# A two-block transformer step on eight cores: output projections, second feed-forward products and norms by token tile, stack copies on three DMA queues, residual sums after the turned norm, and a finer order table

## The edit

- The steps `o`, `ff2`, `ls`, `lz`, `ln` and `store` are each made twice, once for a token tile. A product by token tile takes a PSUM bank of its own.
- The transpose `th`, its high part `tc` and its low part `tl` are three steps, as are the low parts `ql`, `kl` and `cl`. The order table has more entries, and its costs and priorities are new.
- Stack copies are steps by part: `skh` (keys, high) on SyncE's queue, `skl` (keys, low) on GpSimd's, `sqh` (queries, high) on ScalarE's, `sql` (queries, low) on SyncE's.
- The residual sum `rs` on GpSimd waits for `tl`, where it waited for the norm or for the output projection.
- Adding epsilon to the variance moves from GpSimd to VectorE.
- Matmuls on warm_in may write a score bank as well as a dense one.

```diff
+SIZES = {"dense": 2, "score": 4, "probs": 2, "turn": 2}
...
+    "o": [("tensor", 0.97), ("wire", 0.2), ("vector", 0.42)],
+    "skh": [("sync", 2.55), ("wire", 2.3)], "skl": [("gpsimd", 1.15), ("wire", 2.8)],
+    "sqh": [("scalar", 1.25), ("wire", 2.3)], "sql": [("sync", 0.63), ("wire", 2.3)],
+    "rows": [("sync", 0.63), ("wire", 2.0)],
+    "ls": [("vector", 0.58)], "lr": [("gpsimd", 0.8)], "lz": [("vector", 0.45)], "ln": [("vector", 0.5)],
     "rs": [("gpsimd", 1.5)],
...
+HELD = [(("ff1",), ("ff2",), TT), (("q",), ("sqh", "sql"), 2), (("k",), ("skh", "skl"), 2)]
...
+         "rows0": ("sql", 0, 1), "x0": ("sql", 0, 1), "x1": ("sql", 0, 1),
+         "ff1_00": ("sql", 0, 1), "ff1_01": ("sql", 0, 1), "ff2_0": ("sn", 0, 0, 1), "rows1": ("pv", 0, 0, 1),
...
     if kind == "rs":
-        return [(("ln", 0, s), ("ln", 1, s), None, ("o", 1, s), ("o", 2, s))[l]] + ([("rx", 0, 0)] if l == 0 else [])
+        return [("tl", TURNED.index(max(l, 2) if l else 0), s)] + ([("rx", 0, 0)] if l == 0 else [])
...
+def tokens(kind, n, s):
+    return [(kind, n, s, t) for t in range(TT)]
+
+
 def ffn(f, s):
-    return [("ff1", f, s, c) for c in range(NF // 2)] + [("ff2", f, s)]
+    return [("ff1", f, s, c) for c in range(NF // 2)] + tokens("ff2", f, s)
 
 
 def norm(n, s, meanwhile=()):
 
-    return [("ls", n, s), ("lr", n, s), *([("lz", n, s)] if n == 1 else []), *meanwhile, ("ln", n, s)]
+    return [*tokens("ls", n, s), ("lr", n, s), *(tokens("lz", n, s) if n == 1 else []), *meanwhile, *tokens("ln", n, s)]
+
+
+def turned(l, s):
+    return [("th", l, s), ("tc", l, s), ("tl", l, s)]
+
+
+def keys(l, s):
+    return [("k", l, s), ("skh", l, s), ("kl", l, s), ("skl", l, s)]
+
+
+def queries(l, s):
+    return [("q", l, s), ("sqh", l, s), ("ql", l, s), ("sql", l, s)]
 
 
 def lane(s):
 
-    return ([("rows", 0, s), ("ct", 0, s), ("stk", 0, s), ("q", 0, s), ("stq", 0, s)] + maxima(0, s)
-            + [("o", 0, s)] + norm(0, s) + [("rs", 0, s), ("th", 0, s)] + ffn(0, s)
-            + norm(1, s) + norm(2, s, [("rs", 1, s)])
-            + [("th", 1, s), ("k", 1, s), ("stk", 1, s), ("q", 1, s), ("stq", 1, s)] + maxima(1, s, [("v", 1, s)])
-            + [("o", 1, s)] + norm(3, s, [("rs", 3, s)])
-            + [("th", 2, s), ("q", 2, s), ("stq", 2, s)] + maxima(2, s)
-            + [("o", 2, s)] + norm(4, s, [("rs", 4, s)]) + [("th", 3, s)] + ffn(1, s) + [("store", 0, s)])
+    return ([("ct", 0, s), ("skh", 0, s), ("rows", 0, s), ("cl", 0, s), ("skl", 0, s)] + queries(0, s) + maxima(0, s)
+            + tokens("o", 0, s) + norm(0, s) + turned(0, s) + [("rs", 0, s)] + ffn(0, s)
+            + norm(1, s) + norm(2, s)
+            + turned(1, s) + [("rs", 1, s)] + keys(1, s) + queries(1, s) + maxima(1, s, [("v", 1, s)])
+            + tokens("o", 1, s) + norm(3, s)
+            + turned(2, s) + [("rs", 3, s)] + queries(2, s) + maxima(2, s)
+            + tokens("o", 2, s) + norm(4, s) + turned(3, s) + [("rs", 4, s)] + ffn(1, s) + [("store", t, s) for t in range(TT)])
...
+            if l == 0 and kind[1] == "k":
+                src, ready = ctxT[:, s], (ctx_hi, ctx_lo)[part]
+                made = ("cl" if part else "ct", 0, s)
+                eng.wait_ge(ready.sem, ready.after(made))
+            else:
+                src, made = (qT if kind[1] == "q" else kT), (kind[1], l, s)
+                eng.wait_ge(evac(made).sem, evac(made).after(made, 0 if part else 1))
+            if kind[1] == "q":
+                for r in ((0, 1), (2,))[part]:
+                    eng.dma_start(q_stack[r::PARTS, s].bitcast(F32), src[:, part].bitcast(F32)
+                                  ).then_inc(q_stacked[kind, s].sem, 16)
+            else:
+                for r in ((0, 2), (1,))[part]:
+                    for h in range(HALVES):
+                        own = HROWS * h
+                        eng.dma_start(k_stack[own + r:own + HROWS:PARTS, s, :, h].bitcast(F32),
+                                      src[own:own + HROWS, part].bitcast(F32)).then_inc(k_stacked[kind, s].sem, 16)
+
...
-                        sp.wait_ge(evac(("ff2", 1, s)).sem, evac(("ff2", 1, s)).after(("ff2", 1, s)))
-                        sp.dma_start(out[s], y[:, s]).then_inc(stored.sem, 16)
-                sp.wait_ge(stored.sem, 16 * LANES)
+                        t, made = l, ("ff2", 1, s, l)
+                        sp.wait_ge(evac(made).sem, evac(made).after(made))
+                        sp.dma_start(out[s][:, t], y[:, s, t]).then_inc(stored.sem, 16)
+                sp.wait_ge(stored.sem, 16 * LANES * TT)
...
+                    elif kind == "skl":
+                        fill_stack(pool, step)
...
-                        pool.wait_ge(stats.sem, stats.after(("ls", l, s)))
-                        nc.gpsimd.tensor_scalar(vare[:, s], mv[:, s, :, 1], EPS, None, ALU.add
-                                                ).then_inc(eps_added.sem, 1)
-                        pool.wait_ge(eps_added.sem, eps_added.after(step))
+                        pool.wait_ge(stats.sem, stats.after(("ls", l, s, TT - 1)))
                         nc.gpsimd.tensor_tensor(rstd[:, s], vare[:, s], minus_half[:], ALU.pow
                                                 ).then_inc(rstd_ready.sem, 1)
                     elif kind == "rs":
 
-                        if l < 2:
-                            pool.wait_ge(ln_done.sem, ln_done.after(("ln", l, s)))
-                        else:
-                            pool.wait_ge(evac(("o", l - 2, s)).sem, evac(("o", l - 2, s)).after(("o", l - 2, s)))
+                        made = ("tl", TURNED.index(max(l, 2) if l else 0), s)
+                        pool.wait_ge(turned_lo.sem, turned_lo.after(made))
                         if l == 0:
                             pool.wait_ge(shifts_summed, 1)
                             for t in range(TT):
...
-                    elif kind in ("stq", "stk"):
-                        fill_stack(act, step, (0,))
+                    elif kind == "sqh":
+                        fill_stack(act, step)
...
-                    elif kind == "th":
-                        dve.wait_ge(ev.sem, ev.after(step, part=1))
+                    elif kind == "tc":
+                        made = ("th", l, s)
+                        dve.wait_ge(evac(made).sem, evac(made).after(made))
                         nc.vector.tensor_copy(hT[:, s, 0], turned[:, s]).then_inc(turned_hi.sem, 1)
-                        dve.wait_ge(turned_hi.sem, turned_hi.after(step))
+                    elif kind == "tl":
+                        dve.wait_ge(turned_hi.sem, turned_hi.after(("tc", l, s)))
                         nc.vector.tensor_tensor(hT[:, s, 1], turned[:, s], hT[:, s, 0].bitcast(F32), ALU.subtract
-                                                ).then_inc(ev.sem, 1)
+                                                ).then_inc(turned_lo.sem, 1)
                     elif kind == "v":
...
-                        nc.vector.tensor_tensor(y[:, s], d, res[:, s], ALU.add).then_inc(ev.sem, 2)
+                        t = step[3]
+                        nc.vector.tensor_tensor(y[:, s, t], d[:, 0], res[:, s, t], ALU.add).then_inc(ev.sem, 2)
                     elif kind == "ls":
 
-                        src = {0: ("o", 0, s), 1: ("ff2", 0, s), 2: ("ln", 1, s), 3: ("o", 1, s),
-                               4: ("o", 2, s)}[l]
+                        t = step[3]
+                        src = (("o", 0, s, t), ("ff2", 0, s, t), ("ln", 1, s, t), ("o", 1, s, t), ("o", 2, s, t))[l]
                         made = ln_done if l == 2 else evac(src)
                         dve.wait_ge(made.sem, made.after(src))
-                        for t in range(TT):
-                            last = nc.vector.bn_stats(st[:, s, t], y[:, s, t])
-                        last.then_inc(stats_part.sem, 1)
-                        left = eps_added.last(step, of_lane(s, "lr"))
-                        if left:
-                            dve.wait_ge(eps_added.sem, left)
+                        nc.vector.bn_stats(st[:, s, t], y[:, s, t]).then_inc(stats_part.sem, 1)
                         dve.wait_ge(stats_part.sem, stats_part.after(step))
-                        for t in range(TT):
-                            last = nc.vector.bn_aggr(mv[:, s, t], st[:, s, t])
-                        last.then_inc(stats.sem, 1)
+                        last = nc.vector.bn_aggr(mv[:, s, t], st[:, s, t])
+                        if t == TT - 1:
+                            last.then_inc(averaged.sem, 1)
+                            left = rstd_ready.last(step, of_lane(s, "lr"))
+                            if left:
+                                dve.wait_ge(rstd_ready.sem, left)
+                            dve.wait_ge(averaged.sem, averaged.after(step))
+                            nc.vector.tensor_scalar(vare[:, s], mv[:, s, :, 1], EPS, None, ALU.add).then_inc(stats.sem, 1)
                     elif kind == "lz":
 
+                        t = step[3]
```

(93 more changed lines are left out.)

370 lines of the change are left out of this document (186 added, 184 removed), and 74 rows, old and new, of tables (AFTER, BONUS).

## The program it belongs to

```python
# layer 0: cross attention (16 heads of 16), then a feed-forward part, both with a residual and a norm
v, k, q = value_heads @ wv, key_heads @ wk, query_heads @ wq        # value = key = ctx, query = x
attn = softmax(where(mask == 0, -1e20, q @ k.T) / sqrt(256))
x = layernorm((attn @ v) @ w_out + b_out + query, g1, beta1)
x = layernorm(relu(x @ w_ff1 + b_ff1) @ w_ff2 + b_ff2 + x, g2, beta2)
# layer 1: pre-norm self attention, cross attention on ctx, feed-forward
h = _layernorm(x, ln1_g, ln1_b); x = x + _mha(h, h, h, ..., tgt_mask)
h = _layernorm(x, ln2_g, ln2_b); x = x + _mha(h, ctx, ctx, ..., None)
h = _layernorm(x, ln3_g, ln3_b)
return x + relu(h @ ff_w1 + ff_b1) @ ff_w2 + ff_b2
```

## The kernel as it stood

| what | value |
|---|---|
| median of 3 runs | 255.04 us |
| profiled execution: its own time | 254.99 us |
| profiled execution: span of the slowest core | 251.7 us |
| spans of the 8 cores | 244.6 to 251.7 us |
| PE busy | 223.7 us (89%) |
| of it matmuls on warm_in | 40.4 us (121 matmuls) |
| DVE busy | 150.7 us (60%) |
| ACT busy | 90.1 us (36%) |
| POOL busy | 77.5 us (31%) |
| PE idle until a DMA into q_stack landed | 7.6 us in 3 waits, the longest 5.0 us |

### Its profile

One profiled execution on the slowest core, in us unless ns is written; L12 is line 12 of the kernel. 1 busy time (PEld: TensorE's weight loads), 2 busy tenths in 40 slices (PEclk: granted clock), 3 DMA queues, 4 the chain that ended last, 5 costly groups with the idle time before them and its releaser, 6 DMA issues. The chain is left out here.

```text
span 251.7 us, 3874 instructions; the slowest of 8 cores (244.6 to 251.7 us)
## 1 busy us (share of the span) xinstructions
PE 223.7 (89%) x1444; PEld 155.7 (62%) x1444; DVE 150.7 (60%) x304; ACT 90.1 (36%) x182; POOL 77.5 (31%) x130
## 2 busy tenths in 40 slices
PE   5889479979899969679979999997999999899994
PEld 2334245647588959355646757765745666588973
DVE  7449366985732742846987485467998946551101
ACT  5231403766340330111116434741233495431320
POOL 8032429462967386596000002003000003030000
PEclk9799958999999999959999999999999999999999
DMA  5686774370001402813900000405230000000101
GB/s 136 197 256 164 186 264 169 88 222 1 10 0 13 175 3 86 270 60 88 304 30 4 5 5 16 115 8 188 65 128 5 3 4 3 0 0 3 42 0 42
DMA packets 11666, 21.11 MB, mean 84 GB/s; under 512 B 1564, under 2 KB 6636, under 8 KB 11392
## 3 DMA queue, kind: packets, MB, share of 16 engines
q1 hardware_dynamic: 7504, 9.38, 12.2%
q0 software_dynamic: 2096, 9.11, 11.9%
q10 hardware_dynamic: 2048, 2.38, 3.3%
HBM read 10.45 MB, written 0.52 MB: 44 GB/s over the span
## 5 line engine op out<-in xcount | busy, mean ns | idle before, releaser
L1005 DVE TENSOR_REDUCE m_tok<-score_ps 128x2 f32<-128x512 f32 x96 | 59.2, 685 | 18.1 <-PE score_ps L1143 18.0
L924 ACT ACTIVATE probs<-score_ps 128x512 f32<-128x512 f32 x96 | 50.3, 605 | 49.9 <-PE score_ps L1148 49.4
L1143 PE MATMUL score_ps<-k_stack,q_stack 128*128 128x512 f32 x96 | 44.6, 528 | 8.0 <-DMA q_stack<-qT 7.6
L1155 PE MATMUL dense_ps<-warm_in 128*128 128x512 bf16 x121 | 40.4, 434 | 2.2 <-DVE warm_in L930 1.0
L1148 PE MATMUL score_ps<-q_stack,k_stack 128*128 128x256 f32 x192 | 41.1, 334 | 0.4
L812 POOL TENSOR_SCALAR vare<-mv 128x2 f32<-128x2 f32 x10 | 2.2, 219 | 113.7 <-DVE mv L1066 113.7
L1148 PEld LDWEIGHTS score_ps<-q_stack,k_stack 128*128 128x128 f32 x192 | 30.4, 191 | 8.4 <-ACT probs L924 2.6
L1051 DVE TENSOR_TENSOR y<-dense_ps,res 128x512 f32<-128x512 f32 x10 | 6.9, 692 | 40.4 <-PE dense_ps L1274 28.3
L1143 PEld LDWEIGHTS score_ps<-k_stack,q_stack 128*128 128x128 f32 x96 | 18.9, 203 | 16.3 <-issue 8.7
L1274 PE MATMUL dense_ps<-ff_w,hid 128*128 128x256 f32 x128 | 28.4, 380 | 0.4 <-ACT hid L912 0.4
L1274 PEld LDWEIGHTS dense_ps<-ff_w,hid 128*128 128x128 f32 x128 | 24.2, 190 | 4.2 <-issue 0.8
(11 more groups left out here) (93 smaller groups left out, 254.1 us busy)
## 6 DMA issues: line engine op xcount, KB each, us to landing
q_stack<-qT SPq DMA_DIRECT2D x14, 256.0 KB, 2.5
k_stack<-kT SPq DMA_DIRECT2D x24, 128.0 KB, 2.4
ff_w<-in_ff POOLq DMA_DIRECT2D x4, 512.0 KB, 7.2
ff_w<-in_ff POOLq DMA_DIRECT2D x2, 1024.0 KB, 7.1
ff_w<-in_qkv POOLq DMA_DIRECT2D x2, 768.0 KB, 6.5
k_stack<-ctxT ACTq DMA_DIRECT2D x8, 128.0 KB, 3.8
row<-in_rows POOLq DMA_DIRECT2D x2, 512.0 KB, 7.0
q_stack<-qT ACTq DMA_DIRECT2D x4, 256.0 KB, 3.3
```

Source lines behind the costliest of these rows:

```text
L924: nc.scalar.activation(probs[:, use % 2, 2 * kt + k::4], score_ps[:, BANK[step]], ACT.Exp, scale=HD ** -0.5).then_inc(probs_ready.sem, 1)
L1005: nc.vector.tensor_reduce(m_tok[:, s, hs, t, j::HSLOTS], score_ps[:, BANK[step]], AX.X, ALU.max).then_inc(max_taken.sem, 1)
L1143: return nc.tensor.matmul(bank_, q_stack[:, s, slot, P * t:P * t + P], k_stack[:, s, slot], start=(l != 1), stop=True)
L1155: nc.tensor.matmul(into.rearrange("p a (b q) -> p (a b) q", q=P), warm_in[:, 0], warm_in[:].to_broadcast([P, 4, P]), start=True, stop=True)
```

## Measured

Run time went up by 0.72%.

The changed kernel took 254.59 us (median of 12 runs, 253.82 to 256.23). The kernel before took 253.98 us in the 12 runs beside them. The ratio is 1.0072, with a 95% interval of 1.0043 to 1.0102: 0.7% slower, where 249.7 us and a gain of over 2% had been predicted. (The ratio leaves out disturbed runs, such as one of 271.71 us of the kernel before; so it is not the quotient of the two medians.) The profiled execution took 254.04 us.

The account below looks back on a forecast made before the run. The prediction took the real chain as the bound, since part of TensorE's busy time is filler. Last norm 1.4, end 0.5, middle 2.5 and start 1 sum to 5.4 us, or 249.6; it took 249.7 us, range 245.0 to 254.5.

Parts of the forecast that it names:

- The middle: Gap near 102 to 111 us: lane 0's stacks complete 1.5 to 2 us sooner, two norms give 1.4; counted 2.5 us.
- The last norm and the end: Lane 1's last norm: 1.4 us from token tiles and faster normalizing; end: 0.5 us from half-hidden last add and store.
- Copies on three queues at once: Key copies partly on GpSimd's queue, query copies on ScalarE's: lane 0's middle stacks complete about 1.5 to 2 us sooner.
- The residual sums held back: Lane 1's last norm: without the sum on GpSimd, the normalizing pair takes some 0.9 us instead of 1.56, 0.6 us less.
- The start: Start of the kernel: the same split of copies over queues gains perhaps 1 us.
- The strongest way to the other side: Low key copies behind GpSimd's weight loads, slower half-size steps: two late copies of 3 us leave 256 us; no own chance.

Follow-up runs that it names:

- the one attempt: Changed kernel with the loads near 98 us, lane 1's first copies and 1.5 MB of first feed-forward loads all held: 254.9 us, 1.0103 of the kernel before.

## Looking back

### Why the prediction was wrong

The main cause of the outcome, 0.7% slower instead of 2% faster, is that the copies into the stacks (the SBUF tiles that the score products read) run into weight loads. The new order issues lane 0's second-layer query copies at 98.5 to 99.9 us, right behind two loads of 512 KB at 97.95 us. They landed after 7.0 us, where the kernel before had 2.4 to 3.7 us. TensorE stood for 4.92 us and made its next products at half clock. With those loads held until the copies had landed, and the last load of 1 MB moved away as well, the kernel took 250.79 us, 1.0% below the kernel before (0.9898 of its time, interval 0.986 to 0.9937), where the changed kernel was 0.7% above it. That is 1.7%, some 4.4 us. So without this collision the change is a gain, but of 1.0% and not of 2%; the first two points below tell what was counted and did not come.

Point by point:

- *The middle: earlier copies and two shorter norms, 2.5 us to be gained near 102 to 111 us.* This is the step that failed, in three ways. First, the copies had next to nothing to give where they stood. In the kernel before they had landed 2.5 to 5.5 us before lane 0's maxima began, in every core, and in the whole stretch from the end of the first layer's exponentials to the end of those of the second layer's self attention TensorE was idle for DMAs for 0.5 us. The fillers of 3.41 and 2.77 us that the prediction laid to them were followed by the transposes and projections of lane 1's norm, which read none of these copies. Second, the high query copies of this layer were on ScalarE's queue already; only two of the six key copies went to another one. Third, the new order made lane 0's maxima wait for just these copies, and it was taken for granted that a copy issued earlier lands earlier. The last key copy was issued at 95.7 us instead of 104.7 us and the last query copy at 99.4 us instead of 106.4 us, 7.0 us earlier, but it landed at 106.41 us against 108.84 us: 4.6 us of the lead were lost in the queues. The prediction looked at who issues the copies and not at what else was in flight in the new place, although the loads stood in the same window of the old trace at 97.65 us. The stretch grew from 99.8 to 105.7 us (mean of the cores), though TensorE's waits for normalized rows in it fell from 5.0 to 1.0 us. With both groups of loads out of the way it was 100.2 us, so the 2.5 us did not come even then.
- *The last norm and the end, 1.4 + 0.5 us.* The operations became faster as foreseen, and little of it reached the path. The normalizing pair was busy for 0.81 us instead of 1.56 us, but the second of the two stood behind an addition of lane 0, so the pair took 1.60 us from start to end. (With the residual sums let run early again, the first of the two took 0.80 us, and the pair still 1.60 us.) From the end of lane 1's output projection to its normalized rows it was 4.29 us instead of 4.61 us, 0.3 us and not 1.4 us. The transposes of these rows then stood behind lane 0's last product, 2.45 us after the rows were ready, and the chain of 2.3 us from them to the last feed-forward was no longer hidden. From the start of that feed-forward to the end it was 0.3 us less (17.2 against 17.5 us), not 0.5 us. The whole stretch from the last exponentials to the end became 0.9 us shorter, not 1.9 us.
- *Copies on three queues at once.* The split by queue did not decide it. With ScalarE's query copies put back on SyncE's queue, they still took 6.6 us to land and TensorE still waited 4.8 us.
- *The residual sums held back.* The relief of VectorE is real, and the prediction had its cause half right. In the new order, undoing it alone gave 1.0209 of the time of the kernel before instead of 1.0072, but the median of the normalizing operations rose only from 410 to 438 ns, so the fall from 802 ns does not hang on it there. In the old order the same part alone brought them to 408 ns and yet cost 3.2%. In that trace GpSimd issued its two loads at 101.43 instead of 97.65 us, onto the copies, and the key copies took 7.1 us to land instead of 3.1 us.
- *The start, about 1 us from the split of the copies.* The split cost time: lane 0's first maxima began at 18.1 us instead of 16.3 us (median of the cores), and idle time for DMAs in the first stretch rose from 6.7 to 10.0 us. With lane 1's first copies held until lane 0's had landed, the maxima began at 16.7 us, so on three queues lane 1's copies crowd out lane 0's; that gain was taken back within the same stretch. That the stretch as a whole became 1.6 us shorter was luck: it came from less filler and fewer other waits, not from the copies.
- *The strongest way to the other side.* It named late copies that eat the gain, with 256 us, close to the measured 254.6 us, but as low key copies behind loads in GpSimd's own queue. Those of lane 0 landed after 3.2 and 3.7 us there in the changed kernel; the late ones were query copies in the other two queues. The range ended at 254.5 us, and 52% stood for a gain of over 2%.
- *What idle time costs.* No term counted the clock. Summed over the span, time filled by matmuls on the constant tile fell from 23.4 to 19.3 us and idle time not ended by a DMA from 17.1 to 11.1 us (mean of the cores); this is what the change won. Idle time ended by a DMA rose from 9.0 to 20.0 us and the time lost at half clock from 3.0 to 6.8 us.

Three statements of the Trainium skill bear on this. "TensorE: Matmul & The Clock Gate", section "HAM oscillation — how this bites in real kernels", tells of kernels in which TensorE, after waits for DMAs, starts its next work at the lower clock. The trace agrees: idle for 4.92 us, then a granted clock of 0.50 for 4.75 us of real products. "SBUF — State Buffer", section "Who interferes with whom", says that a VectorE instruction with two inputs in SBUF contends with a GpSimd instruction that reads SBUF, and that one in a two-port mode, which `tensor_scalar` can enter, contends with GpSimd too. The trace agrees: 802 ns at the median with the sums beside them, 408 ns with no one longer than 415 ns once the sums were held in the kernel before.

"DMA: Bandwidth & Descriptors", section "Queues, rings and completion order", says that each DMA engine alternates between the queues that have work for it. By that, copies in the other queues would have moved beside the loads. From 102 to 105 us they did: 248 packets of ScalarE's queue beside 120 of GpSimd's. But from 99 to 102 us the trace shows 168 packets of GpSimd's queue and none of the others, though with the loads held the first packets of such a copy moved 1.1 us after its issue; for these 3 us the measurement decides, and what held the copies back is not known.

Not settled: how much of the first layer's waits (10.0 us of DMA idle time) can be had, as the one attempt only moved them; and how much of the 3.2% in the old order the loads alone cost, as no run moved them there.

### What to carry to other kernels

When a change moves work in time, list what will be in flight at its new place, the transfers of other queues above all; the landing time of the old trace holds only for the old neighbours. A large prefetch with slack should wait until the small copy on the critical path has landed: two such edits were worth 1.7% here. A wait put into an in-order queue moves everything behind it, so the same relief for VectorE helped in one order (without it 1.4% more time) and cost 3.2% in the other. And before a copy is made earlier, look in the old trace whether anything waits for it: here the copies had been there for 2.5 to 5.5 us before their use.

### What the runs showed of the hardware

- Copies within SBUF on the queues of ScalarE and SyncE, issued up to 5.8 us after GpSimd's loads of 1 MB, landed 6.4 to 7.6 us after their own issue, whichever of the two queues held them: in the changed kernel, with the query copies back on SyncE's queue, and with the sums held in the kernel before. With the loads held they took 2.4 to 2.9 us. In the changed kernel only the loads' packets moved from 99 to 102 us, and both kinds from 102 to 105 us. A copy issued 0.2 us ahead of such loads was hit too (7.8 us, at 25.02 us in the kernel before).
- Size is no protection. A copy of 16 KB into q_stack, issued at 41.03 us behind loads of 3 MB that had been issued from 32.49 to 35.25 us, held TensorE until 49.80 us in the changed kernel.
- A stall of TensorE can cost more than its length. One of 4.92 us was followed by 4.75 us of products at half clock, which is 2.4 us more. In the run with the loads at 98 us held, waits of 1.01 and 1.03 us, with 0.6 us of products between them, were followed by 3.4 us at half clock, 1.7 us more.
